# Two gathered columns of each 16th edge group of layer 0 copied from x transposed in SBUF, with counts in a moving strip

## The edit

In the preparation x transposed, which was only an operand of the product, is also stored in `table_t` in SBUF (by ScalarE; from the ninth batch on half of it by VectorE). The indices that the copies need are sorted by ScalarE and passed through HBM. In layer 0, groups 31, 47, ... (the last of each round from the second on, 23 of them) gather two columns instead of four; the other two are copied column by column from `table_t` into `cols_t`, by ScalarE and VectorE in turn chunks of 8, and TensorE multiplies them by the first half of W_msg and accumulates them onto the edge product. The counts, which had lain in row 0 of `table_t`, now lie in a strip of 1088 elements that is shifted by 512 once per batch on VectorE. `sums` is no longer cleared as a whole in the preparation: its first 788 columns there, the rest by batch in layer 0. The transposed result for layer 1 goes to `table_t` by five large copies at the end of layer 0 instead of one per batch. Layer 1 keeps four columns.

```diff
-ZERO = 512
-COLS = 4
+PAD = GROUP - FIRST_N * J
+COUNTS = 2 * GROUP + WINDOW
+CLEAR = COUNTS - PAD
+COLS = (2, 4)
+OWN_FROM = (1, 0)
+KEEP = 5
+LATER = 8
...
-                    def clear_sums(i, k):
...
+                    def keep_x(i, k):
+
+                        part = part_of(i, k)
+                        js = range(J) if k < LATER else range(J // 2)
+                        act.copy(nodes_of(table_t, st.item(i, k), part)[:, js.start:js.stop, :],
+                                 ps_x[k % 2][:, js.start:js.stop, 0:part]).then_inc(table_ok, 1)
...
+                        if t == 5:
+                            act.wait_ge(idf_ok, 2)
+                            act.wait_ge(first_in, 16)
+                            act.copy(ids[:, 0, 0:whole, :].rearrange("g q (j p) -> g q j p", j=J),
+                                     ids[:, 1, 0:whole, :].rearrange("g q (p j) -> g q j p", j=J)).then_inc(sorted_ok, 1)
...
-                    st.run(act, BATCHES, [(0, copy_x), (0, clear_sums)], beside=weights)
-                    act.wait_ge(zero_ok, BATCHES)
-                    act.dma_start(row, sums[0:1, :]).then_inc(row_in, 16)
-                    act.wait_ge(row_in, 16)
+                    act.copy(sums[:, 0:CLEAR], spread(nil[:], [P, CLEAR])).then_inc(zero_ok, 1)
+                    st.run(act, BATCHES, [(0, copy_x), (0, keep_x)], beside=weights)
...
+                        act.dma_start(to, ids[PACE - 1::PACE, 0, q, :].rearrange("m (j r) -> m j r", j=J)
+                                      ).then_inc(numbers_out, 16)
...
-                        st.reuse(pe, x_c, i, k, 2)
+                        st.reuse(pe, table_ok, i, k, 2)
...
             def filler(n):
 
+                if layer == 0:
+                    return dve if n % 2 == 1 else act
                 return dve if n % 8 in (1, 4, 6) else act
...
-                for j in range(J):
-                    last = pe.matmul(ps_p[k % 2][:, j, :], eaT[:, k % 2, j, :], wm[:, 1, :], start=True, stop=not head)
+                if is_own(k):
+                    nth = (own_group(i, k) - OWN_FROM[layer] + 1) * cols
+                    pe.wait_ge(filled_act, nth)
+                    pe.wait_ge(filled_dve, nth)
+                for j in range(J):
+                    kept = is_own(k) and j >= J - cols
+                    last = pe.matmul(ps_p[k % 2][:, j, :], eaT[:, k % 2, j, :], wm[:, 1, :], start=True,
+                                     stop=not (head or kept))
+                    if kept:
+                        last = pe.matmul(ps_p[k % 2][:, j, :], cols_t[:, j - (J - cols), :], wm[:, 0, :], start=False, stop=True)
...
-                    to = row[:, bass.ds(first, WINDOW)]
+                    to = row[:, bass.ds(first, WINDOW)] if counts is None else counts[:, bass.ds(place, WINDOW)]
                     dve.tensor_tensor(to, win_cnt[k % 2], to, ALU.add).then_inc(counted, 1)
...
+                    stages["act"] = stages["act"] + [(0, lambda i, k: fill(act, i, k))]
+                    stages["dve"] = stages["dve"][:2] + [(0, lambda i, k: fill(dve, i, k))] + stages["dve"][2:]
...
+            def clear_sums(i, k):
+
+                if is_loop(i) or k < BATCHES - 2:
+                    to = sums[:, bass.ds(st.item(i, k) * GROUP + CLEAR, GROUP)]
+                    act.copy(to, spread(nil[:], [P, GROUP])).then_inc(c["zero"], 1)
+
+            def move_counts(i, k):
...
+                dve.tensor_copy(to, taken).then_inc(c["cr"], 1)
+                dve.wait_ge(c["cr"], st.done(i, k))
+                dve.tensor_copy(counts[:, 0:GROUP], counts[:, GROUP:2 * GROUP]).then_inc(c["moved"], 1)
+                dve.wait_ge(c["moved"], st.item(i, k) * 3 + 2)
+                dve.tensor_copy(counts[:, GROUP:GROUP + WINDOW], counts[:, 2 * GROUP:COUNTS]).then_inc(c["moved"], 1)
+                dve.wait_ge(c["moved"], st.item(i, k) * 3 + 3)
+                dve.memset(counts[:, GROUP + WINDOW:COUNTS], 0.0).then_inc(c["moved"], 1)
...
+            def keep_table(n):
...
+                        act.copy(table_t[:, lo:hi], sums[:, lo:hi])
...
-                if keep:
+                if keep and not is_loop(i) and k >= BATCHES - 2:
                     act.copy(nodes_of(table_t, st.item(i, k), part), ps_t[:, :, 0:part])
                 act.copy(nodes_of(sums, st.item(i, k), part), ps_t[:, :, 0:part]).then_inc(c["init"], 1)
```

More of the change, by code:

```diff
@@ L207, in build @@
         base_f = sb("base_f", [1, GROUPS])
[L208 removed]
+        bases = sb("bases", [1, GROUPS, 2], I32)
+        base_i = bases[:, :, 0]
         win0 = sb("win0", [P, WINDOW])
@@ L282, in build @@
             first_in, first_f, first_t, first_ok = sem("first_in"), sem("first_f"), sem("first_t"), sem("first_ok")
-            head_in, row_in = [sem(f"head_in{g}") for g in range(HEAD)], sem("row_in")
+            head_in, numbers_out, table_ok, table_half, sorted_ok = [sem(f"head_in{g}") for g in range(HEAD)], sem("numbers_out"), sem("table_ok"), sem("table_half"), sem("sorted_ok")
             x_in = [sem(f"x_in{s}") for s in range(8)]
@@ L375, in copy_x @@
                         st.reuse(act, x_m, i, k, 2)
+                        st.reuse(act, table_half, i, k, 2)
                         act.wait_ge(x_t, st.done(i, k))
                         act.copy(xT[:, k % 2, :, 0:part], ps_x[k % 2][:, :, 0:part]).then_inc(x_c, 1)
-                    def clear_sums(i, k):
[L381 to L384, removed]
+                    def keep_x(i, k):
[3 more added lines that the diff above has]
+                                 ps_x[k % 2][:, js.start:js.stop, 0:part]).then_inc(table_ok, 1)
                     def weights(t):
@@ L396, in _ @@
                     act.wait_ge(const_ok, 10)
-                    st.run(act, BATCHES, [(0, copy_x), (0, clear_sums)], beside=weights)
-                    act.wait_ge(zero_ok, BATCHES)
-                    act.dma_start(row, sums[0:1, :]).then_inc(row_in, 16)
-                    act.wait_ge(row_in, 16)
+                    act.copy(sums[:, 0:CLEAR], spread(nil[:], [P, CLEAR])).then_inc(zero_ok, 1)
+                    st.run(act, BATCHES, [(0, copy_x), (0, keep_x)], beside=weights)
+                    act.wait_ge(sorted_ok, 1)
+                    per = P // PACE
+                    for q in range(whole):
+                        to = numbers_dram[1:1 + J, q * per * P:(q + 1) * per * P].rearrange("j (m r) -> m j r", r=P)
+                        act.dma_start(to, ids[PACE - 1::PACE, 0, q, :].rearrange("m (j r) -> m j r", j=J)
+                                      ).then_inc(numbers_out, 16)
+                        to = numbers_dram[0, q * per * P:(q + 1) * per * P].rearrange("(m r) -> m r", r=P)
+                        act.dma_start(to, ids[PACE - 1 - SHIFT::PACE, 0, q, 0:P]).then_inc(numbers_out, 16)
+                    act.wait_ge(zero_ok, 1)
+                    act.wait_ge(table_ok, BATCHES)
+                    act.wait_ge(numbers_out, 16 * 2 * whole)
                 @block.tensor
@@ L497, in _, with keep_x @@
                     dve.wait_ge(early_in, 32)
+                    def keep_x(i, k):
+                        if k < LATER:
+                            dve.sem_inc(table_half, 1)
+                            return
+                        part = part_of(i, k)
+                        dve.wait_ge(x_c, st.done(i, k))
+                        dve.tensor_copy(nodes_of(table_t, st.item(i, k), part)[:, J // 2:J, :],
+                                        xT[:, k % 2, J // 2:J, 0:part]).then_inc(table_half, 1)
                     def table_rows(i, k):
@@ L549, in build, with edge_stages @@
             sem.join()
-        def edge_stages(layer, ph, sem, se, win_at, own=None, by_sp=False, raw_bank=None):
+        def edge_stages(layer, ph, sem, se, win_at, own=None, by_sp=False, raw_bank=None, counts=None):
             L = sem.name
@@ L579, in edge_stages @@
             if own is not None:
-                cols_t = sb(L + "cols_t", [P, BUFS, P], F32, ph)
-                filled_act, filled_dve, col_t = sem("filled_act"), sem("filled_dve"), sem("col_t")
+                cols = COLS[layer]
+                bufs = cols if layer == 0 else BUFS
+                cols_t = sb(L + "cols_t", [P, bufs, P], F32, ph)
+                filled_act, filled_dve = sem("filled_act"), sem("filled_dve")
+                col_t = sem("col_t") if layer == 1 else None
                 turn_fill_act, turn_fill_dve = sem("turn_fill_act"), sem("turn_fill_dve")
             def is_own(k):
-                return own is not None and k % PACE == PACE - 1 and k < OWN_GROUPS * PACE
+                return own is not None and k % PACE == PACE - 1 and OWN_FROM[layer] * PACE <= k < OWN_GROUPS * PACE
             if by_sp:
@@ L681, in filler, with load_numbers @@
             def filler(n):
+                if layer == 0:
+                    return dve if n % 2 == 1 else act
                 return dve if n % 8 in (1, 4, 6) else act
             def complete(k):
```

(126 more changed lines are left out.)

62 lines of the change are left out of this document (36 added, 26 removed).

## The program it belongs to

```python
# layer 0: message of each edge from its source row and its attributes, mean by dst
msg = jax.nn.relu(jnp.concatenate([x[src], edge_attr], axis=-1) @ W_msg + b_msg)
summed = jax.ops.segment_sum(msg, dst, num_segments=n)
counts = jax.ops.segment_sum(jnp.ones((msg.shape[0],), x.dtype), dst, num_segments=n)
h = jnp.concatenate([x, summed / jnp.maximum(counts, 1.0)[:, None]], axis=-1) @ W_upd + b_upd
h = layer_norm(h) * gamma + beta
x = _layernorm(x + jax.nn.relu(h + x))
# layer 1: hW = gelu(layer_norm(x)) @ W_conv; segment_sum of hW[src] * dinv[src] * dinv[dst]
# with self loops; residual, layer norm, two-layer MLP with gelu; layer norm
```

## Where the time went without the edit

| | |
|---|---|
| time, median of 3 runs | 3858.12 us (3857.32 to 3860.95) |
| the profiled execution | 3853.94 us, span 3852.1 us |
| busy share of the span: PE, VectorE, ScalarE, GpSimd | 65%, 51%, 48%, 73% |
| indirect gathers on GpSimd from the tables | 2954, busy 2788.2 us |
| one-column copies, ScalarE / VectorE (layer 1) | 7680 / 4608 |
| first gather of layer 0 from its table, last, first of layer 1 | 80.2 us, 1969.5 us, 2009.0 us |
| clears of `sums` in the preparation | 25, 15.3 us on ScalarE |

### One profiled run, no edit

One profiled execution on the slowest core, in us unless ns is written; L12 is line 12 of the kernel. 1 busy time (PEld: TensorE's weight loads), 2 busy tenths in 40 slices (PEclk: granted clock), 3 DMA queues, 4 the chain that ended last, 5 costly groups with the idle time before them and its releaser, 6 DMA issues. The chain is left out here.

```text
span 3852.1 us, 104652 instructions
## 1 busy us (share of the span) xinstructions
PE 2515.0 (65%) x15343; PEld 2247.4 (58%) x15343; DVE 1952.1 (51%) x9758; ACT 1843.3 (48%) x10096; POOL 2821.1 (73%) x2995
## 2 busy tenths in 40 slices
PE   6877777777777776777655556556566556655655
PEld 5867766666666666666554445545555445444544
DVE  4555445444454445444364555555555555555552
ACT  3433333333334333333245556566666665665662
POOL 4777777777777777777747777777777777777774
PEclk9987778788788888787775556556555655655656
DMA  8444434444444444444742222222222222222221
GB/s 203 126 120 119 122 114 117 117 122 116 114 115 119 120 114 117 119 119 116 101 83 56 65 61 61 64 64 61 64 64 62 64 64 61 61 67 61 61 66 42
DMA packets 207463, 354.60 MB, mean 92 GB/s; under 512 B 78311, under 2 KB 86258, under 8 KB 206829
## 3 DMA queue, kind: packets, MB, share of 16 engines
q0 software_dynamic: 95552, 195.88, 20.0%
q10 hardware_dynamic: 58838, 104.87, 9.7%
q1 hardware_dynamic: 52438, 48.44, 5.1%
HBM read 323.28 MB, written 25.60 MB: 91 GB/s over the span
## 5 line engine op out<-in xcount | busy, mean ns | idle before, releaser
L656 POOL DMA_INDIRECT got<-table,both_idx x2954 | 2788.2, 944 | 975.9 <-issue 863.0
L823 PE MATMUL both_window<-both_hot,got 128*128 128x64 f32 x3128 | 692.4, 398 | 722.3 <-issue 415.9
L823 PEld LDWEIGHTS both_window<-both_hot,got 128*128 128x128 f32 x3128 | 646.3, 306 | 790.0 <-issue 506.0
L752 ACT COPY both_cols_t<-table_t 128x1 f32 x7680 | 814.2, 187 | 477.9 <-issue 477.2
L752 DVE COPY both_cols_t<-table_t 128x1 f32 x4608 | 553.9, 154 | 403.7 <-issue 401.9
L847 DVE TENSOR_TENSOR both_msg<-both_ps_p,got 128x512 f32<-128x512 f32 x383 | 264.1, 690 | 861.6 <-DMA got<-table,both_idx 656.4
L785 ACT ACTIVATE both_msg<-both_msg 128x512 f32<-128x512 f32 x391 | 246.1, 629 | 929.7 <-DVE both_msg L847 919.1
L823 PE MATMUL both_window<-both_hot,both_msg 128*128 128x64 f32 x3128 | 468.8, 300 | 288.9 <-DVE both_hot L834 152.3
L823 PEld LDWEIGHTS both_window<-both_hot,both_msg 128*128 128x128 f32 x3128 | 445.8, 220 | 322.4 <-DVE both_hot L834 164.3
L801 PE MATMUL both_ps_p<-wm,both_eaT 128*128 128x128 f32 x3128 | 506.5, 314 | 0.0
L801 PEld LDWEIGHTS both_ps_p<-wm,both_eaT 128*128 128x128 f32 x3128 | 473.8, 231 | 0.0
(11 more groups left out here) (149 smaller groups left out, 2118.8 us busy)
## 6 DMA issues: line engine op xcount, KB each, us to landing
both_ea<-in_edge_attr ACTq DMA_DIRECT2D x390, 256.0 KB
both_single<-table SPq DMA_DIRECT2D x5888, 0.5 KB
got<-table,both_idx POOLq DMA_INDIRECT x2954
xb<-in_x SPq DMA_DIRECT2D x24, 256.0 KB, 8.1
table<-shared SPq DMA_DIRECT2D x24, 256.0 KB, 5.3
both_xb<-in_x SPq DMA_DIRECT2D x24, 256.0 KB
x_dram<-both_x SPq DMA_DIRECT2D x24, 256.0 KB
table<-both_u SPq DMA_DIRECT2D x24, 256.0 KB
```

Source lines behind the costliest of these rows:

```text
L656: pool.indirect_dma_start(out=got[:, s, j, :], out_offset=None, in_=table, in_offset=bass.IndirectOffsetOnAxis(ap=idx[:, s, j:j + 1], axis ...
L752: copied = act.copy(to, row_of) if eng is act else dve.tensor_copy(to, row_of)
L823: last = pe.matmul(win_sum[k % 2], rows, hot[:, k % 4, j, :], start=(j == 0), stop=(j == J - 1))
```

## Measured

New time over old: 0.9955, so close to no change.

The changed kernel takes 3841.06 us (median of 5 runs, 3835.13 to 3845.14) against 3858.12 us before: a ratio of 0.9955 with a 95% interval of 0.994 to 0.9969. It is faster by 17 us, where 53 were forecast; the time lies near the upper end of the forecast range of 3794 to 3845 us.

The account below looks back on a forecast made before the run. The prediction took GpSimd's gathers to set layer 0's pace: 3858 us, less 57 for 46 gathers, plus 4 for additions outside the rounds, gave 3805 us, range 3794 to 3845.

Parts of the forecast that it names:

- VectorE's sum: VectorE in a layer 0 round: 38 us busy, 31 of copies, 1.5 for the strip, together 70 to 71 of 76.1 us.
- That just fits: Layer 0: VectorE's 70 to 71 us plus perhaps 5 us of waiting for TensorE fit a round of 76.1 us.
- VectorE's copies: Layer 0: half of a round's 256 one-column copies, 154 ns plus 87 ns of issue each, 31 us for 128.
- The strip of counts: Layer 0, VectorE: moving the strip of counts was estimated at 1.5 us a round.
- The wait for TensorE: Layer 0: about once a round VectorE waits some 7 us for TensorE's product; perhaps 5 us stay.
- The preparation and the end of layer 0: Outside the rounds: +0 to +3 us for the preparation, +0 to +3 us more for the table copy ending layer 0.
- The value of a gather: GpSimd in layer 0: one gather costs about 1.247 us by the starts, so 46 fewer save 57.4 us.
- The eight slots of gathered rows even out bursts: Layer 0: the eight slots of gathered rows would even out bursts in VectorE's load.
- The way to the other side: Layer 0: copies, node work and waits on VectorE and TensorE don't overlap; rounds 79.5 us, kernel 3884 us; slower had 0.08.
- Its middle case: Layer 0: copies, node work and waits partly fail to overlap; 77.5 us a round, kernel 3837 us; no separate chance.
- ScalarE at about 61 of 76 us: Layer 0: ScalarE goes from 0.37 busy to about 61 of 76 us by copies of 187 ns and issue, and fits.

## Looking back

### Why the prediction was wrong: VectorE's round was summed up 3 us too short, with less than 1 us to spare

The main cause of the measured outcome: two fewer gathers in each of 23 rounds of 16 edge groups are worth 57 us, but after six such rounds VectorE, not GpSimd, set the pace of layer 0, at 78.5 us a round, as much as the 78.6 us of before. GpSimd then paused for up to 3.8 us once or twice a round, 34.3 us in all, and the backlog made the end of layer 0 longer, most of its 11.4 us. With 96 instead of 128 of a round's column copies on VectorE and nothing else changed, the pauses were gone and the kernel took 3783.1 us, where the kernel before took 3852.3 and the changed one would by its ratio have taken about 3835.

- The step that failed is VectorE's sum, 38 us of work as before, 31 of copies and 1.5 for the strip of counts, "70 to 71 us of 76.1", and 5 more of waiting for TensorE: "That just fits". VectorE's 1000 us from 500 to 1500 us, by rounds of 78.5 us, are 38.7 us of work other than the copies (39.5 forecast), 28.6 of copies with the issue around them (31 forecast), 5.2 of waits for TensorE (5 forecast), 3.3 of standing still at the jump that ends a turn of the loop, and 2.7 of short gaps and other small waits. The last two were put at nothing; they are 6.0 us, and 3.0 over the sum of 75.5 when the terms that came out smaller are taken off. The gathers take 76.3.
- The stand at the jump is one part of it. It was 0.4 us before, and 3.2 to 3.3 us with the longer loop. With the loop of layer 0 written out over two rounds, so half the jumps, the kernel took 3813.6 us beside 3852.3 before: 17.5 us less of pauses than in the changed kernel, but not all 34.3. That edit halved the jumps of ScalarE, TensorE and SyncE as well, so what VectorE's stand alone costs is not shown. Layer 1 of the kernel before already stood so, 30.8 us in 10 times from 2500 to 3500 us.
- VectorE's copies were forecast at 31 us a round, 154 ns and 87 ns of issue each. That took the mean duration of one copy for what it keeps the engine busy, but the copies overlap: layer 1 of the kernel before has 553.9 us busy for 4608 of them, 120 ns each, and so 26.5 us for 128. In the changed kernel 1634 copies keep VectorE busy for 180.8 us of 1000, 111 ns each, but the issue is larger than forecast: 38.6 us stand before copies and 144.8 us before the sum that follows them, whose address is loaded as the last short copy starts, and is now two numbers instead of one (0.54 us after 0.30). 180.8 + 38.6 + 144.8 = 364 us per 204 groups are 28.6 us for 16 groups. That the term was near was luck: two errors of opposite sign. Whether the copies behind the sum, or the address loaded earlier, would have given these 144.8 us back was not tried.
- The strip of counts, 1.5 us, was right in its instructions, two copies and a clear of 0.47 to 0.49 us and a copy of 0.25, together 1.7 us; its share in the longer address load was not foreseen. The wait for TensorE, "perhaps 5 us", was 61.9 us for 204 groups, 4.9 us a round, and 5.2 with the small ones: right.
- The preparation and the end of layer 0 were forecast at 0 to +3 us each. The preparation came out below: the first gather starts at 79.4 us after 80.2, and a pause of 6.7 us at 96.8 us of the kernel before is missing in the changed one; why was not examined. The end was +11.4 us: 8.4 are backlog, as VectorE's last addition of gathered rows starts 16.3 us after the last gather instead of 7.9. Without the five table copies the stretch between the layers was 3.8 us shorter, so they make at most that much.
- The value of a gather, 1.247 us, and the 57.4 us in all were right. With the copies cut to four a round layer 0 had 1825.7 us of gathers without pauses, and with the copies shared 3 to 5 it had 1826.1 us, after 1889.3 before.
- "The eight slots of gathered rows even out bursts" was true for bursts, and hid the matter for six rounds. A deficit that recurs each round they only put off.
- The way to the other side was named with the right mechanism, copies, node work and waits that don't overlap. Its middle case, 77.5 us a round and 3837 us, is near what came, but by other parts: some six rounds at 76.3 us and fourteen at 78.5, an earlier pause gone and a longer end. It was given too little weight, as 75.5 us in a round of 76.1 leaves no room for an error of 1%.
- ScalarE at about 61 of 76 us was right in that it fits, and too high, since its copies overlap too (814.2 us busy for 7680 before, 106 ns each and not 187): it was busy for 532.4 of 1000 us and in issue for 113.3, 50.7 us a round. It waited 207.5 of 1000 us for VectorE's sums, and it took 32 more copies a round without delaying a gather.

### What to carry to other kernels

Work moved off the pacing engine pays only as far as the next engine has room, and the room must be counted as busy time plus issue plus the waits that recur each round plus what a longer loop costs at its jump. Here the sum came out 4% short, so where it ends closer to the round than that, split the work so that the fuller engine gets less of it. Short instructions put ahead of an address load also take from it what it used to hide behind. Look at the waits of the engine that receives the work: here its largest one, 380.5 of 1000 us for gathers, had vanished from the rows, and it had become the pacemaker, though the delayed engine named ScalarE as its releaser. Follow such a releaser one step back: ScalarE itself had been waiting for VectorE. Deep buffers turn such a deficit into a late one, so compare the pitch of the first rounds with that of the last.

### What the runs showed of the hardware

Some loops of this program stand for about 3 us at each jump back, with the wait put down to issue. VectorE stood with 309 instructions from jump to jump (3.4 us), 588 (3.2 us) and, in layer 1 before the change, 614 (30.8 us in 10 times from 2500 to 3500 us), and not with 287 (0.4 us). ScalarE stood with 475 (3.2 to 3.8 us), and not with 190 or 196. SyncE, with 426, stood for 2.4 to 4.1 us, before the change too. What decides between 287 and 309, the length or where the loop lies in the program, was not tried. The Trainium skill, "Runtime: NRT & Kernel Launch", section "Instruction fetch mechanics", ties such a stall to a branch target outside the two pages held. That the queue of instructions moved 64 packets in 1000 us with no stand on VectorE and ScalarE, 133 with a stand on VectorE alone and 230 with one on both agrees with it in kind.

A one-column copy of 153 ns starts every 111 ns or so when they follow each other. After eight of them the first long instruction, whose address had to be loaded into a register, started 0.7 us later, put down to issue. A load of one number took about 0.30 us on VectorE, of two about 0.54 us.
